# Reordering the last frames' chain, splitting the last down products by token half, and adding filler products in the attention tiles

### What is the reference?

```python
for w, g, b, s in zip(conv_ws, ln_gs, ln_bs, strides):       # 7 layers of 128 channels
    h = _conv1d(h, w, s)
    h = gelu(layernorm_over_channels(h) * g + b)
h = _fp32_layernorm(h, fln_g, fln_b) @ proj_w + proj_b       # 128 -> 192
h = h + attention(_layernorm(h))        # 12 heads of 16; segments are 64 tokens, each token set within its own clip
...
h = h + moe(_layernorm(h))              # 8 experts, top 2, hidden 192, and a shared expert, hidden 768
```

### Which lines change?

It has three parts. In the last frames, the projection of batch 0 comes after the second-to-last group's products instead of before, fillers are fewer and elsewhere, GpSimd takes both remaining groups' powers before any frame's, and VectorE's and GpSimd's orders of scaling, statistics, normalisation and copies are rearranged, with all three token copies last. In the attention, `CLOCK_AT` adds fillers after the value products of steps 5, 6 and 7, and three more in step 7. For the last chunk of the down products TensorE waits for each token half's gating on its own; VectorE adds two blocks per instruction, and the stores wait on the new counts.

```diff
+CLOCK_AT = {5: 3, 6: 2, 7: 2}
-PROJ_RSTD, LN1_RSTD = (1, 2, 5), (3, 4, 6)
+PROJ_RSTD, LN1_RSTD = (1, 2, 4), (3, 5, 6)
 # stores (SyncE)
-                sp.wait_ge(acc_done, NF + 2 * (k + 1))
+                sp.wait_ge(acc_done, NF + k + 1)
 # TensorE, last groups
-                if g.n == GROUPS - 2:
-                    project(0)
-                if g.n >= GROUPS - 2:
-                    keep_clock(4, 7)
+                if g.n == GROUPS - 1:
+                    keep_clock(2, 7)
...
                 if g.n == GROUPS - 2:
+                    project(0)
                     turn_group(every[turned_to - BEFORE_TAIL + 2])
                     turned_to += 1
-                    keep_clock(8, 7)
                     turn_frames(1)
                     project(1)
-                    keep_clock(4, 7)
+                    keep_clock(2, 7)
...
             keep_clock(10, 7)
             turn_group(TAIL[-1])
-            turn_tokens1(0)
             turn_frames(2)
             project(2)
+            keep_clock(8, 7)
+            turn_tokens1(0)
             turn_tokens1(1)
-            keep_clock(15, 7)
+            keep_clock(4, 7)
             turn_tokens1(2)
 # TensorE, attention steps
+                if step_a == NT - 1:
+                    pe.wait_ge(h2_ready, OUT_STEP[NT - 2] + 1)
+                    keep_clock(3, 6)
                 if step_a in OUT_STEP:
                     output(OUT_STEP[step_a])
...
                     values(step_a - 2)
+                if step_a in CLOCK_AT:
+                    keep_clock(CLOCK_AT[step_a], 4)
 # TensorE, down products
-                else:
+                elif d < len(DOWN) - 1:
                     pe.wait_ge(gated, 2 * sum(len(experts(j)) for j in range(chunks[0] + 1)))
                 opens, closes = d < 2, d == 0 or d == len(DOWN) - 1
                 for f in range(NF):
+                    if d == len(DOWN) - 1 and f in (0, NF // 2):
+                        pe.wait_ge(gated, 2 * sum(len(experts(j)) for j in range(chunks[0])) + (1 if f == 0 else 2) * len(experts(chunks[0])))
 # GpSimd
                 if g.n == GROUPS - 3:
                     rstd_frames(0)
-                if g.n == GROUPS - 2:
-                    rstd_frames(1)
-                    rstd_frames1(0)
+            rstd_frames(1)
+            rstd_frames1(0)
+            rstd_frames(2)
             rstd_frames1(1)
-            rstd_frames(2)
             rstd_frames1(2)
 # VectorE, last groups
                     dve.wait_ge(fold_ready, 2)
-                    scale_frames(0, range(3))
                 if g.n == GROUPS - 1:
-                    stats_frames1(0, (3,))
-                    stats_frames(1)
-                    join_frames(1, frame_stats)
-                    join_frames(0, ln1_stats)
-                    scale_frames(1)
-                    stats_frames1(1)
-                    join_frames(1, ln1_stats)
-
+                    scale_frames(0, (2, 3))
+                    stats_frames1(0)
...
                 if g.n == GROUPS - 2:
-                    scale_frames(0, (3,))
-                    stats_frames1(0, range(3))
+                    scale_frames(0, (0, 1))
                 if g.n == GROUPS - 1:
-                    norm_frames(0, range(3))
+                    stats_frames(1)
+                    join_frames(1, frame_stats)
+                    join_frames(0, ln1_stats)
...
-            norm_frames(0, (3,))
-            norm_frames(1)
+            scale_frames(1)
             stats_frames(2)
             join_frames(2, frame_stats)
-            copy_frames(0)
+            stats_frames1(1)
+            join_frames(1, ln1_stats)
+            norm_frames(0, (0, 1))
             scale_frames(2)
             stats_frames1(2)
             join_frames(2, ln1_stats)
+            norm_frames(0, (2, 3))
+            norm_frames(1)
+            norm_frames(2)
+            copy_frames(0)
             copy_frames(1)
-            norm_frames(2)
             copy_frames(2)
 # VectorE, down products
-                    else:
-                        dve.wait_ge(acc_done, f + 1)
-                        nc.vector.tensor_tensor(acc[:, f, :], part, acc[:, f, :], ALU.add).then_inc(acc_done, 1)
+                    elif f % 2:
+                        dve.wait_ge(acc_done, NF)
+                        two = acc[:, f - 1:f + 1, :]
+                        nc.vector.tensor_tensor(two, ps[:, 4 + f // 2, 0:2 * E].rearrange("p (f e) -> p f e", e=E), two,
+                                                ALU.add).then_inc(acc_done, 1)
```

More of the change, by code:

```diff
@@ L1766, in add_down @@
                         dve.wait_ge(down_done, NF // 2 * k + f // 2 + 1)
-                    part = ps[:, 4 + f // 2, E * (f % 2):E * (f % 2) + E]
                     if k == 0:
-                        nc.vector.scalar_tensor_tensor(acc[:, f, :], part, small[:, 1, f:f + 1], acc[:, f, :],
-                                                       ALU.mult, ALU.add).then_inc(acc_done, 1)
-                    else:
-                        dve.wait_ge(acc_done, f + 1)
-                        nc.vector.tensor_tensor(acc[:, f, :], part, acc[:, f, :], ALU.add).then_inc(acc_done, 1)
+                        nc.vector.scalar_tensor_tensor(acc[:, f, :], ps[:, 4 + f // 2, E * (f % 2):E * (f % 2) + E], small[:, 1, f:f + 1],
+                                                       acc[:, f, :], ALU.mult, ALU.add).then_inc(acc_done, 1)
+                    elif f % 2:
[3 more added lines that the diff above has]
+                                                ALU.add).then_inc(acc_done, 1)
             for kind, k in FFN_ORDER[EARLY_UNITS + 3:]:
```

### What did one profiled run look like?

How to read it: one execution, slowest core, us unless ns; L and a number is a source line. 1 busy time by engine, 2 the same in 40 slices (tenths; PEclk the granted TensorE clock), 3 DMA queues, 4 the chain that set the end, 5 groups by cost and what they waited for, 6 DMA issues and landing times.

```text
span 527.0 us, 11975 instructions
## 1 busy us (share of the span) xinstructions
PE 509.4 (97%) x4251; PEld 491.7 (93%) x4251; DVE 316.1 (60%) x725; ACT 273.8 (52%) x440; POOL 277.8 (53%) x352
## 2 busy tenths in 40 slices
PE   8999999999999999999999999889999899999997
PEld 7899999999999999999999999779898799999996
DVE  4577777777777777777784455856256765122222
ACT  1566767676767676767674457653245552012111
POOL 3565858585858585858533379755412400145434
PEclk7999999999999999999999999999999899999999
DMA  6400000000000000000007100001500000600001
GB/s 157 118 2 1 1 2 0 0 0 0 0 0 0 0 0 0 0 0 0 0 2 299 61 2 2 0 2 39 187 2 4 1 2 3 240 1 0 1 0 46
DMA packets 6496, 15.47 MB, mean 29 GB/s; under 512 B 1424, under 2 KB 5311, under 8 KB 5696
## 3 DMA queue, kind: packets, MB, share of 16 engines
q1 hardware_dynamic: 6464, 15.03, 8.4%
HBM read 13.82 MB, written 1.20 MB: 29 GB/s over the span
## 4 chain that ended last, share of the span: by engine, by line
PE 80%; ACT 6%; DVE 5%; issue 5%; POOL 2%; SPq 1%; DMA 0%; POOLq 0%; DVEq 0%; ACTq 0%
PE ps L676 26%; PE ps L1014 6%; PE ps L727 6%; PE ps L684 4%; PE ps L686 4%; PE ps L685 4%; PE ps L658 4%; ACT early L1078 3%; PE ps L620 2%; PE ps L993 2%; PE ps L994 2%; PE ps L997 2%; PE ps L995 2%; PE ps L996 2%; PE ps L650 2%
## 5 line engine op out<-in xcount | busy, mean ns | idle before, releaser
L1062 ACT ACTIVATE sq<-ps 128x512 f32<-128x512 f32 (+3 forms) x107 | 60.1, 562 | 114.9 <-PE ps L686 81.6
L1245 POOL TENSOR_TENSOR rstd<-vare,neg_half 128x4 f32<-128x4 f32 (+3 forms) x107 | 104.6, 978 | 9.7 <-POOL vare L1242 2.6
L676 PE MATMUL ps<-shared,x 128*128 128x128 f32 (+1 forms) x696 | 104.5, 298 | 0.4 <-ACT x L1069 0.4
L676 PEld LDWEIGHTS ps<-shared,x 128*128 128x128 f32 x696 | 93.6, 191 | 4.0 <-ACT x L1069 0.6
L676 PE MATMUL ps<-shared,early 128*128 128x128 f32 x672 | 89.5, 275 | 0.9 <-ACT early L1069 0.7
L1242 POOL TENSOR_TENSOR vare<-var,eps 128x4 f32<-128x4 f32 (+3 forms) x107 | 27.4, 256 | 116.3 <-DVE var L1391 116.3
L1391 DVE TENSOR_REDUCE var<-sq 128x4 f32<-128x512 f32 (+3 forms) x107 | 67.7, 633 | 34.4 <-ACT sq L1062 34.1
L676 PEld LDWEIGHTS ps<-shared,early 128*128 128x128 f32 x672 | 82.9, 192 | 1.5 <-ACT early L1069 0.9
L1237 POOL TENSOR_TENSOR rstd<-vare,neg_half 128x10 f32<-128x10 f32 x40 | 78.1, 1954 | 6.7 <-DVE vare L1364 5.4
L1398 DVE TENSOR_TENSOR yn<-ps,rstd 128x512 f32<-128x512 f32 (+3 forms) x107 | 68.2, 638 | 9.3 <-POOL rstd L1245 9.1
L1069 ACT ACTIVATE x<-ps,col 128x512 f32<-128x512 f32 (+3 forms) x96 | 71.3, 743 | 4.1 <-PE ps L727 4.1
(11 more groups left out here) (217 smaller groups left out, 961.0 us busy)
## 6 DMA issues: line engine op xcount, KB each, us to landing
x<-gate_table SPq DMA_DIRECT2D x1, 3072.0 KB, 11.3
shared<-in_down SPq DMA_DIRECT2D x1, 1728.0 KB, 7.8
wg_a<-in_gate SPq DMA_DIRECT2D x1, 1152.0 KB, 5.0
wg_b<-in_gate SPq DMA_DIRECT2D x1, 1152.0 KB, 7.4
wu_a<-in_up SPq DMA_DIRECT2D x1, 1152.0 KB, 9.7
wu_b<-in_up SPq DMA_DIRECT2D x1, 1152.0 KB, 12.0
shared<-in_x SPq DMA_DIRECT2D x2, 450.0 KB, 7.0
shared<-in_conv_w SPq DMA_DIRECT2D x1, 640.0 KB, 8.6
```

What stands on the lines that cost most here:

```text
L676: return nc.tensor.matmul(prod[g.bank][:, P * t:P * (t + wide)], src[:, P * frame:P * frame + P], cw[:, base + block:base + block + wide, ...
L1245: pool.tensor_tensor(rstd[:, g.par, 0:t], vare[:, g.par, 0:t], neg_half[:, 0:t], ALU.pow).then_inc(rstd_done, 1)
```

### How fast was the old version?

| what | value |
| --- | --- |
| median of 3 runs | 529.93 us |
| profiled execution, its own time | 528.83 us |
| its span in the profile | 527.0 us |
| TensorE busy | 509.4 us (97%) |
| VectorE busy | 316.1 us (60%) |
| GpSimd busy | 277.8 us (53%) |
| ScalarE busy | 273.8 us (52%) |
| TensorE's share of the chain that ended last | 80% |

### What was predicted before the run?

TensorE was taken as busy nearly throughout, so only its waits and slow stretch could give time back: 0.8 + 1.3 + 0.5 = 2.6 us, from 529.93 to about 527.3 us, range 525.3 to 529.3.

### Faster or slower?

New time over old: 0.9954, so close to no change.

The changed kernel took 526.63 us (median of 4; 526.50 to 527.48), the kernel before, beside it, 530.01 us (median of 4): ratio 0.9954, interval 0.9934 to 0.9975. Repeated with more executions it was 527.82 us (12) against 529.44 us (23): ratio 0.9967, interval 0.9954 to 0.9981. Over all runs of the study the means are 527.50 us (16 executions of the changed kernel) and 529.29 us (54 later ones of before): 1.79 us less.

The account below looks back on a forecast made before the run.

Parts of the forecast that it names:

- The attention end: From 414 to 417 us TensorE runs at granted clock 0.51; if fillers hold the clock, about 1.3 us comes back.
- The end: Last down products wait for both token halves though the first is gated earlier; with pairwise addition, 0.5 us gained.
- The last frames: Reordered chain before the query products removes two waits but delays token copies: net gain 0.8 us.
- the two holes: Last frames: two-tile group's products wait behind first projection and four fillers (1.3 us), its transposes behind fillers (0.6); both vanish.
- The giving back: All token copies after the last normalisation, with fillers and last transposes queued there, delay the query products: about 1.1 us lost.
- What lies between: Stretches between the three changed places are TensorE's own work and should only shift.
- The feared loss: Thinner fillers before the query products let the clock fall there, costing as much as at 414: 1.5 us.
- The way to the other side: Clock falls at the query products (1.5 us) and late copies eat the frames' gain: about 530.4 us; chance of slower 0.05.

### Why was the prediction right, and which terms were mis-sized?

The main cause: ten filler products in the gaps of the last attention tiles keep TensorE from falling to half clock there (the dip). In the profiled execution of before it ran at a granted clock of 0.51 for the 3 us after 414, which is the 1.2 GHz level, and the stretch from the seventh tile's transposes to the first hidden unit took 6.81 us; with the fillers it took 5.54 us. Put into the kernel before with nothing else, they gave 5.54 us too; with all the changes to the frames and none of the fillers, the stretch took 6.97 us in an execution that dipped. Each execution lists its mean granted clock, which a dip lowers by 0.003 to 0.004; by it, 37 of 54 executions of before dip, and none of 36 with the fillers. In the changed kernel with the fillers left out and everything else kept, 4 of 10 dip. The rest of the gain is the frames' new order, 0.37 us, and the start of the last down products on half the tokens, 0.55 us. The new order may itself make the dip rarer (6 of 20 executions dip with it and no fillers, 43 of 64 without it); this was not predicted and is not settled.

- *The attention end, 1.3 us: right in size, wrong in how often.* The failed step is that the dip is there in every execution: I read it from one profiled execution and counted it for every one. It costs 1.27 us between the traces, and 1.10 to 1.24 us between executions of before with and without it. It is there in 37 of 54, so on the average keeping it away is worth 1.27 x 37/54 = 0.87 us. The fillers cost nothing that shows where there is no dip: put in alone, they left the span within 0.1 us of the executions of before that do not dip, and the 40.3 us from the query products to the seventh tile's transposes are the same with and without them.
- *The end, 0.5 us: right, by TensorE's start and not by the pairwise addition.* TensorE starts the last down products on the first token half, and the last stretch fell from 7.70 to 7.15 us; with this part alone it was 7.13 us. The tail behind the products did not shrink (3.07 us before, 3.09 after), so the paired addition, which the prediction counted in, gave nothing that shows. In the changed kernel GpSimd has the first half gated at 519.19 and the second at 520.92; the 24 products of the last two chunks begin at 518.55 and half of their 4.06 us is over at 520.58, so the first blocks of the last chunk find their half ready, and the second half is ready before its blocks come up.
- *The last frames, 0.8 us: the mechanism was right, the size twice too large.* The net gain was 0.37 us, in the changed kernel and with the frames' new order alone. Of the two holes that I counted at 1.3 and 0.6 us, the first gave 1.38 us (the products waited 1.44 us for their turn before, 0.06 after). The second gave only 0.21 us (0.67 to 0.46): the step that failed is that the new order takes the hole away. I overlooked that two fillers still stand ahead of those transposes. The giving back, 1.1 us, was right: from the last normalisation to the query products it takes 2.23 us against 1.05 before, 1.18 more, because all token copies run one after the other behind it. With a small part of these copies and without the four fillers beside them, it took 1.33 us.
- *What lies between only shifts: right.* 40.29 against 40.31 us, and 99.25 against 99.31 us.
- *The feared loss, that thinner fillers let the clock fall in the query products: it did not come.* The granted clock there was 1.00 in the changed kernel, though TensorE was busy only 2.17 and 2.42 of 3.00 us in the two stretches before 373.
- *The way to the other side, 530.4 us, does not add up from its parts:* 527.3 us with 1.5 us for a lower clock in the query products and without the 0.8 us of the frames is 529.6 us.

The sum then reads 0.37 + 0.87 + 0.55 = 1.79 us on the average. The difference of the means of 54 and 16 executions (529.29 and 527.50 us) is 1.79 us too, give or take 0.4 by their scatter, so agreement to the last digit is chance. I predicted 2.6 us and 527.3 us, with a range of 525.3 to 529.3 that holds both measured medians. That 527.3 us lies so near the mean of 527.50 is partly luck: I took off 0.8 us too much, from a time before (529.93 us) that lay 0.6 us above the mean of the later executions. The first measurement, 526.63 us and 3.4 us less, exceeded the sum, most likely by the draw of its few executions: three of the changed kernel's four had the shorter opening (the first 15 us, which the change does not touch and which differ by up to 1.7 us in either kernel), against 7 of its 16 in all, and the repeat gave 1.6 us less by medians.

### What carries over to other kernels?

A drop of the granted clock in one trace is a chance, not a fixed price: count it over many executions by their mean clock before putting it into a sum. Fillers that fitted into waits of the engine cost nothing that could be measured here (0.1 us over ten executions), and bought back a loss that two thirds of the executions had. When a serial chain is moved forward, look at what was moved behind it and count it as a term of its own: of the 1.6 us that the chain gained in the frames, 1.2 went there. A hole goes only if nothing is left in the queue in front of it: the two fillers that stayed ahead of the transposes ran from 361.65 to 362.09, nearly all of the 0.46 us that was left of 0.67.

### What did the runs show of the hardware that was not expected?

Nearly the same idle pattern does not always lower TensorE's clock. In the kernel before, with busy times of 2.10, 2.50 and 1.63 of 3.00 us in the three stretches up to 414, the clock then fell to 0.51. In the changed kernel without its fillers, with 2.10, 2.50 and 1.62, it stayed at 1.00. With the frames' new order alone (2.10, 2.50, 1.88) it fell later in the work: it was 0.91 from 415 to 416 and 0.50 from 416, about 1.6 us behind the start of the seventh tile's transposes, where in the kernel before it was 0.53 from 414 to 415, about 0.8 us behind them. No single wait of TensorE in the before kernel's stretch was longer than 0.84 us. It rose again after a stretch of 3.00 us busy out of 3.00. What decides was not found in these profiles. The Trainium skill, "TensorE: Matmul & The Clock Gate", part 1 (section "What's actually happening"), says that the activity window is free-running and does not restart with the kernel, so that a change of clock can come at different places from run to run. The two falls at different places agree with that; the page does not say that a fall can stay out altogether, and no run here varied it on purpose.

The first 15 us, which the change does not touch, come in a shorter and a longer form, and the executions with the shorter one are those with the lower listed clock. In the kernel before they are 1.2 to 1.4 us shorter in span than the others (mean spans of 526.99 against 528.22 us with a dip, 525.75 against 527.12 us without), though the traced one ran at 0.50 from 8 to 14 us. The cause is open; a lower mean clock alone is no sign of a slower execution here.
